# Attention weights transposed by DMA, a longer lead of the exponential, a written-out start and a tail in halves

**Profiler page.** One profiled execution on the slowest core, in us unless ns is written; L12 is line 12 of the kernel. 1 busy time (PEld: TensorE's weight loads), 2 busy tenths in 40 slices (PEclk: granted clock), 3 DMA queues, 4 the chain that ended last, 5 costly groups with the idle time before them and its releaser, 6 DMA issues.

```text
span 1293.0 us, 25254 instructions
## 1 busy us (share of the span) xinstructions
PE 1229.6 (95%) x8736; PEld 872.9 (68%) x8736; DVE 1109.4 (86%) x3322; ACT 1028.5 (80%) x1847; POOL 781.9 (60%) x621
## 2 busy tenths in 40 slices
PE   4879999999999999999999999999999999999993
PEld 3646666767667777776776776777677677667762
DVE  7769999999988888888888888888899999997755
ACT  4377887888788888878888888888889998998763
POOL 2426576556646646655664665566577767767753
PEclk9689999999999999999999999999999999999997
DMA  8822332243121212111111212211232233222311
GB/s 283 243 58 74 82 75 58 72 87 72 33 38 38 26 34 42 25 34 31 37 25 34 42 26 34 41 26 42 50 75 79 78 74 72 79 59 63 82 50 66
DMA packets 151952, 82.00 MB, mean 63 GB/s; under 512 B 108176, under 2 KB 144016, under 8 KB 151824
## 3 DMA queue, kind: packets, MB, share of 16 engines
q1 hardware_dynamic: 149520, 76.19, 25.2%
q10 hardware_dynamic: 2304, 4.20, 1.0%
HBM read 42.62 MB, written 12.58 MB: 43 GB/s over the span
## 4 chain that ended last, share of the span: by engine, by line
PE 86%; POOL 5%; DVE 4%; ACT 2%; issue 2%; DMA 1%; ACTq 0%; SPq 0%; POOLq 0%; DVEq 0%
PE f_bank L390 36%; PE f_bank L378 35%; PE xb L365 9%; PE xb L354 3%; PE s_bank L344 2%; PE f_bank L399 1%; POOL nrm L892 1%; POOL nrm L887 1%; POOL rs L876 1%; POOL x_lo L907 1%; POOL w_lo L911 1%; DVE x_store L738 1%; DVE mask L641 1%; DVE g_lo L727 1%; DMA attn_b_row<-in_L_gnn_attn_b 1%
## 5 line engine op out<-in xcount | busy, mean ns | idle before, releaser
L390 PE MATMUL f_bank<-w_hi,g_hi 128*128 128x256 bf16 x1536 | 418.6, 273 | 8.1 <-DVE x_store L733 3.1
L390 PE MATMUL f_bank<-w_lo,g_hi 128*128 128x256 bf16 x1536 | 418.6, 273 | 0.0
L390 PE MATMUL f_bank<-w_hi,g_lo 128*128 128x256 bf16 x1536 | 418.6, 273 | 0.0
L887 POOL TENSOR_TENSOR nrm<-nrm,g_row 128x1024 f32<-128x1024 f32 x48 | 113.8, 2371 | 341.0 <-DVE n_lo L721 341.0
L521 ACT ACTIVATE g_hi<-f_bank 128x512 bf16<-128x512 f32 x384 | 227.8, 593 | 108.2 <-PE f_bank L390 104.7
L513 ACT ACTIVATE f_bank<-f_bank,b_col 128x512 f32<-128x512 f32 x384 | 252.4, 657 | 76.6 <-PE f_bank L378 71.3
L378 PE MATMUL f_bank<-nt_hi,w_hi 128*128 128x512 f16 x768 | 293.0, 382 | 12.2 <-DVE g_lo L727 11.9
L378 PE MATMUL f_bank<-nt_lo,w_hi 128*128 128x512 f16 x768 | 292.9, 381 | 0.0
L378 PE MATMUL f_bank<-nt_hi,w_lo 128*128 128x512 f16 x768 | 292.9, 381 | 0.0
L727 DVE TENSOR_TENSOR g_lo<-f_bank,g_hi 128x512 bf16<-128x512 f32 x384 | 260.3, 678 | 25.7 <-ACT g_hi L521 24.6
L630 DVE SCALAR_TENSOR_TENSOR junk<-x_store,attn_row 128x256 f32<-128x256 f32 x384 | 239.1, 678 | 8.6 <-DMA attn_b_row<-in_L_gnn_attn_b 8.6
(11 more groups left out here) (66 smaller groups left out, 2111.8 us busy)
## 6 DMA issues: line engine op xcount, KB each, us to landing
x_store<-in_x SPq DMA_DIRECT2D x16, 512.0 KB, 5.0
stage<-in_adj SPq DMA_DIRECT2D x16, 512.0 KB, 3.9
mask<-mask_store SPq DMA_DIRECT2D x32, 256.0 KB, 2.7
stage<-in_x SPq DMA_DIRECT2D x16, 512.0 KB, 3.9
out<-stage SPq DMA_DIRECT2D x16, 512.0 KB, 2.9
x_store<-in_L_gnn_W SPq DMA_DIRECT2D x6, 1024.0 KB, 12.0
mask_store<-mask ACTq DMA_DIRECT2D x16, 256.0 KB, 3.3
g_row<-in_L_gnn_g SPq DMA_DIRECT2D x2, 384.0 KB, 11.6
```

What stands on the lines that cost most here:

```text
L390: mm = pe.matmul(f2_bank[:, t, :], a[q % 3][:, t * P:(t + 1) * P], b[:, l, c, :], start=(c == 0 and i == 0 and t % 2 == 0), stop=(c == FC ...
L887: pool.tensor_tensor(b, b, across(g1_row, layer(u)), ALU.mult).then_inc(s_hb1, 1)
```

**Timings so far.**

- median of three runs: 1294.67 us
- the profiled execution, its span: 1294.78 us, 1293.0 us
- TensorE busy: 1229.6 us (95%)
- VectorE busy: 1109.4 us (86%)
- ScalarE busy: 1028.5 us (80%)
- GpSimd busy: 781.9 us (60%)
- chain that ended last: PE, POOL, DVE: 86%, 5%, 4%

**Task.**

```python
mask = adj + eye(256) > 0
y = x
for l in range(3):
    si, sj = y @ attn_w[l, :256], y @ attn_w[l, 256:]
    s = leaky_relu(si[:, :, None] + sj[:, None, :] + attn_b[l], 0.2)
    attn = softmax(where(mask, s, -inf))
    h = layernorm(y + attn @ y, g1[l], beta1[l])
    ff = gelu(h @ W1[l] + b1[l]) @ W2[l] + b2[l]      # 256 -> 1024 -> 256
    y = layernorm(h + ff, g2[l], beta2[l])
out = layernorm_plain(x + y)
```

**Change tried.** The eight TensorE transposes a unit are gone. ScalarE rounds the exponentials in their own layout to `p_hi`, VectorE subtracts to `p_lo`, and two DMA transposes write `pt_hi` and `pt_lo`. Exponential, rounding and subtraction for unit u+3 now stand in iteration u (the exponential stood there before, the transposes, rounding and subtraction of unit u+2 beside it); `node_dots` moves from u+4 to u+5. The per-feature columns are loaded as rows and transposed once by TensorE. The order of the start and of iterations 0 to 2 is written out on each engine; the loop starts at 3. The last unit is summed, normalised and stored in two halves with fused passes.

```diff
-            def p_transposes(w):
-                pe.wait_ge(s_exp, T * (w + 1))
...
-                        mm = pe.transpose(xb_pt[:, t // R, c, (t % R) * P:(t % R + 1) * P],
-                                          e1[:, t, c * P:(c + 1) * P], ident[:])
             def p_high(w):
-                act.wait_ge(s_pt, w + 1)
+                act.wait_ge(s_exp, T * (w + 1))
                 if w > 0:
-                    act.wait_ge(s_agg, G * w)
-                act.activation(pt_hi[:].rearrange("p g c i -> p (g c i)"), xb[:], ACT.Identity).then_inc(s_pthi, 1)
+                    act.wait_ge(s_pthi, 16 * w)
+                act.activation(p_hi[:], e1[:].rearrange("p t n -> p (t n)"), ACT.Identity).then_inc(s_phi, 1)
             def p_low(w):
...
+                dve.tensor_tensor(p_lo[:], e1[:].rearrange("p t n -> p (t n)"), p_hi[:], ALU.subtract)\
+                   .then_inc(s_plo, 1)
+            def transpose_p_high(w):
+                if w > 0:
+                    sp.wait_ge(s_agg, G * w)
+                sp.wait_ge(s_phi, w + 1)
+                sp.dma_start(pt_hi[:].rearrange("p t c n -> p (t c) n"), p_hi[:], transpose=True).then_inc(s_pthi, 16)
...
             def aggregate(w, g):
                 if g == 0:
-                    pe.wait_ge(s_ptlo, w + 1)
+                    if w > 0:
+                        pe.wait_ge(s_y, T * w)
+                    pe.wait_ge(s_pthi, 16 * (w + 1))
+                    pe.wait_ge(s_ptlo, 16 * (w + 1))
# SyncE, the start and the loop's step
+            load_adj(0)
             load_x(0)
+            load_attn()
             load_x(1)
+            load_columns()
             load_adj(1)
+            load_adj(2)
             load_w1(0)
             load_x(2)
+            transpose_p_high(0)
+            load_x(3)
+            store_mask(0)
+            transpose_p_low(0)
+            load_adj(3)
             load_w2(0)
...
+                if u + 3 < U:
+                    transpose_p_high(u + 3)
+                    transpose_p_low(u + 3)
# TensorE, the loop
+                if front:
+                    scores(u + 4)
                 hidden(u, 3)
                 project(u, 0)
                 hidden(u, 4)
-                if agg_:
-                    p_transposes(u + 2)
                 project(u, 1)
                 hidden(u, 5)
-                project(u, 2)
-                hidden(u, 6)
                 if agg_:
                     aggregate(u + 2, 0)
-                project(u, 3)
+                project(u, 2)
                 if agg_:
                     aggregate(u + 2, 1)
-                if front:
-                    scores(u + 4)
+                hidden(u, 6)
+                project(u, 3)
                 hidden(u, 7)
                 project(u, 4)
# VectorE, the last unit
+            def last_centre(g):
...
+                    dve.scalar_tensor_tensor(z[:, t, :], z[:, t, :], mv[1][:, t, 0:1], g2_row[:, L - 1, :],
+                                             ALU.subtract, ALU.mult).then_inc(s_qt, 1)
+            def last_scale(g):
...
+                    dve.scalar_tensor_tensor(o[:, t, :], z[:, t, :], rs[1][:, t:t + 1], o[:, t, :],
+                                             ALU.mult, ALU.add).then_inc(s_ot, 1)
...
+            last_sum(0)
+            last_sum(1)
+            last_centre(0)
+            last_scale(0)
+            last_centre(1)
+            last_scale(1)
```

More of the change, by code:

```diff
@@ L209, in gnn_kernel @@
         s_norm3 = sem("s_norm3")
+        s_warm = sem("s_warm")
+        s_half = sem("s_half")
+        s_zt = sem("s_zt")
+        s_bnt = sem("s_bnt")
+        s_mvt = sem("s_mvt")
+        s_vet = sem("s_vet")
+        s_rst = sem("s_rst")
+        s_xt = sem("s_xt")
+        s_qt = sem("s_qt")
+        s_ot = sem("s_ot")
+        s_bno = sem("s_bno")
+        s_mvo = sem("s_mvo")
+        s_veo = sem("s_veo")
+        s_rso = sem("s_rso")
+        s_nmo = sem("s_nmo")
+        s_lastn = sem("s_lastn")
+        s_lasto = sem("s_lasto")
         def x_home(u):
@@ L261, in transpose_n, with transpose_n_low @@
                   .then_inc(s_nthi, 16)
+            def transpose_n_low(w):
+                if w >= 2:
+                    sp.wait_ge(s_f1, FC * (w - 1))
                 sp.wait_ge(s_nlo, w + 1)
@@ L307, in _ @@
-            row(attn_row[:, 1:L, :], attn_w[1:L].partition_broadcast(P), s_row)
-            row(g2_row[:], g2.partition_broadcast(P), s_row)
-            row(beta2_row[:], beta2.partition_broadcast(P), s_row)
-            load_x(4)
+            transpose_n_high(0)
+            transpose_p_low(1)
+            load_x(4)
+            transpose_n_low(0)
+            load_x(5)
+            load_rows()
+            transpose_p_high(2)
+            store_mask(2)
             load_adj(4)
-            for l in range(1, L):
-                load_w2(l)
@@ L314, in _ @@
-            transpose_n(0)
+            transpose_p_low(2)
+            load_late_rows()
+            transpose_n_high(1)
             load_adj(5)
+            store_mask(3)
+            transpose_n_low(1)
+            load_w2(1)
+            transpose_p_high(3)
+            transpose_p_low(3)
+            load_x(6)
+            load_adj(6)
+            store_mask(4)
+            transpose_n_high(2)
+            load_adj(7)
+            transpose_n_low(2)
+            transpose_p_high(4)
+            transpose_p_low(4)
@@ L317, in step @@
+            load_x(7)
+            transpose_n_high(3)
+            store_mask(5)
+            load_adj(8)
+            transpose_n_low(3)
+            store_mask(6)
+            transpose_p_high(5)
+            load_x(8)
+            load_w2(2)
+            store_mask(7)
+            transpose_p_low(5)
             def step(u):
@@ L405, in _ @@
             scores(1)
[L406 to L411, removed]
+            columns()
+            shift_through_w1(0)
+            scores(2)
+            aggregate(0, 0)
+            aggregate(0, 1)
             shift_through_w1(1)
-            scores(2)
-            p_transposes(1)
             shift_through_w1(2)
-            for g in range(G):
-                aggregate(1, g)
@@ L418, in _ @@
             scores(3)
-            pe.wait_ge(s_b1, 1)
+            aggregate(1, 0)
+            aggregate(1, 1)
+            pe.wait_ge(s_whi, 1)
             pe.wait_ge(s_w1lo, KD)
-            pe.wait_ge(s_w2lo, 1)
-            pe.wait_ge(s_whi, 2)
-            def iteration(u, prev, agg_, front):
+            hidden(0, 0)
+            hidden(0, 1)
+            scores(4)
+            pe.wait_ge(s_b1, L)
+            hidden(0, 2)
+            pe.wait_ge(s_whi, 2)
+            pe.wait_ge(s_w2lo, 1)
@@ new lines, in _ @@
+            project(0, 0)
+            hidden(0, 3)
+            project(0, 1)
+            hidden(0, 4)
+            project(0, 2)
+            hidden(0, 5)
+            project(0, 3)
+            aggregate(2, 0)
+            hidden(0, 6)
+            aggregate(2, 1)
+            project(0, 4)
+            hidden(0, 7)
+            project(0, 5)
+            hidden(1, 0)
+            project(0, 6)
+            hidden(1, 1)
+            project(0, 7)
+            hidden(1, 2)
+            scores(5)
@@ new lines, in _ @@
+            hidden(1, 3)
+            project(1, 0)
+            hidden(1, 4)
+            project(1, 1)
+            aggregate(3, 0)
+            hidden(1, 5)
+            project(1, 2)
+            hidden(1, 6)
+            project(1, 3)
+            aggregate(3, 1)
+            project(1, 4)
+            hidden(1, 7)
+            project(1, 5)
+            hidden(2, 0)
+            project(1, 6)
+            hidden(2, 1)
+            project(1, 7)
+            hidden(2, 2)
+            scores(6)
@@ L425, in iteration @@
+            hidden(2, 3)
+            project(2, 0)
+            hidden(2, 4)
+            project(2, 1)
+            aggregate(4, 0)
+            project(2, 2)
+            hidden(2, 5)
+            aggregate(4, 1)
+            hidden(2, 6)
+            project(2, 3)
+            hidden(2, 7)
+            project(2, 4)
+            def iteration(u, agg_, front):
                 hidden(u, 0)
-                if prev:
-                    project(u - 1, 5)
+                project(u - 1, 5)
                 hidden(u, 1)
-                if prev:
-                    project(u - 1, 6)
+                project(u - 1, 6)
@@ L457, in _ @@
                     pe.wait_ge(s_whi, 2 * L)
-                iteration(u, u > 0, u + 2 < U, u + 4 < U)
-            for c in range(5, FC):
-                project(U - 1, c)
+                iteration(u, u + 2 < U, u + 4 < U)
+            project(U - 1, 5)
+            project(U - 1, 6)
+            q = FC * (U - 1) + FC - 1
+            pe.wait_ge(s_glo, q + 1)
+            for t in range(T):
+                for i, (a, b) in enumerate(((g_hi, w2_hi), (g_hi, w2_lo), (g_lo, w2_hi))):
+                    mm = pe.matmul(f2_bank[:, t, :], a[q % 3][:, t * P:(t + 1) * P], b[:, L - 1, FC - 1, :],
```

(354 more changed lines are left out.)

239 lines of the change are left out of this document (126 added, 113 removed).

**Outcome.** The edit saved 1.1% of the run time.

The changed kernel takes 1280.18 us (median of four runs, 1275.3 to 1281.33) against 1294.07 us in the same session: a ratio of 0.9885, with a 95% interval of 0.9872 to 0.9898. That is 13.9 us won where about 67 us were forecast. The profiled execution has a span of 1279.3 us.

The account below looks back on a forecast made before the run. TensorE was taken to bound the steady part at 25.0 us a unit, with VectorE next. The sum was 1294.7 - 40 (transposes) + 5 (stalls) - 25 (start) - 7 (tail) = 1228 us, 8 times in 10 between 1208 and 1250.

Parts of the forecast that it names:

- The saving on TensorE: Steady units: taking eight weight transposes a unit off TensorE saves about 0.9 us a unit, 40 us over about 45 units.
- rounding down and subtracting are only moved: Weight split in each unit: ScalarE and VectorE still make one pass each after the move.
- 5 us given back to stalls: First layer: VectorE needs about 23.4 us a unit against a new unit of 24.1, so new stalls cost 5 us.
- VectorE was the next limit: Steady part: VectorE comes next after TensorE, busy 181.81 of 200 us, and 65.52 of 70 in 160 to 230 us.
- The start: Filling costs about 74 us; earlier loads, contiguous parameter loads and interleaved first three iterations win some 25; least certain term.
- The tail: Behind the last matmuls lie 19.4 us; two halves, with two passes fused away, save 7 us.
- The rival that was named, the DMA queue: Added transposes hold up the in-order DMA queue; TensorE waits 2 us a unit, about 1320 us; chance of slower 0.03.

Follow-up runs that it names:

- leaving the work out: Changed kernel with GpSimd's low part of x (from unit 6) and skip-term product (from unit 3) cut to one column in the loop: 1230.42 us, one run.

**Why the prediction was wrong.**

The main cause: the change took 1.14 us a unit off TensorE, but gathered work that can't run beside GpSimd's passes in VectorE's stretch between two units, from its last subtraction for the first product of one unit to the first of the next. GpSimd held VectorE up there by about 4 us a unit, and in the first two layers TensorE then waited about 1.3 us a unit for VectorE. Delaying GpSimd's pass on the low part of x until VectorE had finished that stretch, with nothing else altered, took the kernel from 1280.18 to 1236.89 us.

Of the 53 us that are missing against the forecast, 30 are in the units, 21 in the start and 3 in the tail.

- **The saving on TensorE was right, and a little small.** It was put at 0.9 us a unit from the 1.08 us that the eight transposes were busy. Where nothing else binds, in the third layer of the changed kernel, and everywhere from unit 5 to 43 with GpSimd held back, a full unit takes 23.90 us instead of 25.04: 1.14 us. From start to start the transposes took 0.87 us of TensorE's stream, as forecast. The other 0.27 us is a step between the two products that took 0.49 us once a unit before, where 0.22 is usual, and is gone; no run was made on its cause.

- **The step that failed: "rounding down and subtracting are only moved", with 5 us given back to stalls.** These stalls cost 39.6 us in units 6 to 33 alone: 708.7 us as changed, 669.1 with GpSimd held back. The number of passes is the same, but the move altered two things.
  - One operand changed its memory. Before, the subtraction for the weights read one tile in PSUM, where TensorE's results land, and one in SBUF, and took 1.23 us right beside GpSimd's pass of 2.14 us. After, it reads two SBUF tiles, and in units 4 to 10 it took 3.15 us beside a GpSimd pass of 2.32 us; the four-column addition of the row bias behind it took 2.31 us instead of 0.22 beside GpSimd's next pass. The Trainium skill states this rule in "SBUF — State Buffer", section "Who interferes with whom": a VectorE instruction with two SBUF inputs contends with a GpSimd instruction that reads SBUF, one with at most one SBUF input outside the 2-port modes does not. The trace agrees, with 3.15 against 1.23 us for the same subtraction. The row bias reads one tile and a column of scalars; whether it ran in a 2-port mode no trace here shows.
  - The order of VectorE and GpSimd changed. In units 11 to 32, most of the slow ones, the moved subtraction keeps its 1.21 us. There two of the four dot products, which read two SBUF tiles in both kernels, take 2.34 and 2.56 us instead of 0.42, because they now stand beside two GpSimd passes. Before, one dot was held up. So the operand's memory is not what costs in these units, and no run altered it alone.

  Either way VectorE loses about 4.0 us between the last subtraction of one unit and the first of the next: (3.15 - 1.22) + (2.31 - 0.22) or 2.34 + 2.56 - 2 * 0.42. The kernel before lost 2.1 us a unit in this way, and TensorE, the slower engine, did not wait for it.

- **Why 4 us of VectorE cost 1.3 us of TensorE.** TensorE can run ahead by the three PSUM banks of the first product. Two subtractions that free them stood 7.67 us apart, and a chunk then waited 1.23 us (20.2 us in 16 waits in 400 us). With the gap at 4.06 us there was no such wait at all in the steady units. So the unit grew to 23.90 + 1.3 to 1.4 = 25.25 to 25.30 us, above the 25.04 of before. The length of the gap is not all of it: the kernel before had one of 7.46 us in each unit, and no wait of TensorE is listed for it. There both halves of the aggregation, a chunk of the second product and the scores stood between the two chunks that needed these subtractions, and the chunks started 5.66 us apart. The change put the stretch between two units, where only a chunk of the second product and the scores part them: they start 4.44 us apart, 1.23 us of it the wait. No run put the stretch elsewhere, so what another place would win is not shown. TensorE's timelines have these chunks, before and then after:

```profile
618.17 0.38 PE L378 MATMUL f_bank<-nt_hi,w_hi 128*128 128x512 f16 x1
...
623.83 0.38 PE L378 MATMUL f_bank<-nt_hi,w_hi 128*128 128x512 f16 x1
```

```profile
632.44 0.38 PE L455 MATMUL f_bank<-nt_hi,w_hi 128*128 128x512 f16 x1
...
636.88 0.39 PE L455 MATMUL f_bank<-nt_hi,w_hi 128*128 128x512 f16 x1 [1.23 <-DVE g_lo L936]
```

- **The third layer escaped without any experiment.** By its trace, the final statistics stand before the last subtraction there, VectorE comes about 1.3 us later to its dots, GpSimd's pass on the low part of x starts only behind its own extra small operations, and no dot meets it: all take 0.41 to 0.42 us. The unit with more work was the faster one. No run tests this reading.

- **That VectorE was the next limit was right, the reason wrong.** The prediction compared VectorE's 23.4 us a unit with 24.1. With GpSimd held back VectorE is busy 20.9 us in a unit of the first layer with a mask and 19.5 us in one of the second; the busy time that was read as work held 2 us of waiting. And it was one stretch that bound, not the sum: in a slow unit of the second layer VectorE was still idle for 2.0 of 25.3 us.

- **The start was mis-sized: 25 us forecast, 3.8 us measured** (unit 6 begins at 223.6 instead of 227.4 us). The first activation came only 1.9 us earlier, and VectorE was busy 95.56 of 100 us from 80 to 180 us. Cutting GpSimd's passes of the start to one column, which leaves out work that the kernel needs, shortened the time from the first activation to that of unit 4 from 114.4 to 96.1 us. The prediction had looked at loads and at TensorE's granted clock (0.59 before and 0.61 after in 40 to 60 us) and not at the pair of VectorE and GpSimd. How much of these 18 us is VectorE being held up, and how much results of GpSimd that come sooner, is open.

- **The tail was mis-sized: 7 us forecast, 4.4 measured.** The halves stand: a sum over half the unit takes 0.69 us where a full-width pass took 1.24. But VectorE's order puts the final statistics of the unit before ahead of the last subtraction, and those wait for three GpSimd passes. VectorE's timeline of the changed kernel shows it:

```profile
1258.41 0.69 DVE L936 TENSOR_TENSOR g_lo<-f_bank,g_hi 128x512 bf16<-128x512 f32 x1 [1.92 <-ACT g_hi L659]
1261.78 1.41 DVE L915 BATCH_NORM_STATS2 bs<-stage 128x6 f32<-128x256 f32 x4 [2.68 <-POOL stage L1231]
...
1263.62 0.66 DVE L936 TENSOR_TENSOR g_lo<-f_bank,g_hi 128x512 bf16<-128x512 f32 x1
1265.20 0.69 DVE L1152 TENSOR_TENSOR x_store<-f_bank,nrm 128x512 f32<-128x512 f32 x1 [0.92 <-PE f_bank L595]
```

  What another order would win there wasn't tried.

- **The rival that was named, the DMA queue, is not it.** No wait of TensorE in the changed kernel is put down to a DMA transpose, and with GpSimd held back the same transposes run at a unit of 23.90 us and a DMA share of 0.30 to 0.37. The price of about 1320 us that the prediction gave this rival comes out only with the 40 us of the transposes taken off as well: 1294.7 - 40 - 25 - 7 + 48 * 2 = 1319.

With the one wait, the kernel stands at 1236.89 us, inside the range that was given for the change itself, but not by the forecast's sum. The start wins 7.7 us of 25 and the tail 4.4 of 7, and the units make up half of that shortfall: 45 us where the sum had 35.

**What to carry to other kernels.**

When an operand moves from PSUM to SBUF, or an operation to another place, count the SBUF inputs of the VectorE instruction and look which GpSimd passes it will stand beside: the subtraction took 1.23 us there with one SBUF input and 3.15 with two. Read a VectorE group's shortest instruction beside its mean; the difference times the count is an estimate of the waiting that the busy share counts as work, and it shows what room is really there. And where two engines shut each other out, a wait that orders them (the engine with slack goes second) can win as much as leaving the work out: 28 units took 669.1 us either way, and the one line won 43 us.

**What the runs showed of the hardware.**

VectorE and GpSimd shut each other out in both directions, and it goes by who comes first. GpSimd's pass on the new x takes 2.36 us where only subtractions that read PSUM run beside it, and 3.28 us where it starts 0.16 us behind VectorE's subtraction `n_lo`, which reads two SBUF tiles. By the timelines of the changed kernel:

```profile
517.37 1.22 DVE L930 TENSOR_TENSOR n_lo<-nrm,n_hi 128x1024 f16<-128x1024 f32 x1
517.53 3.28 POOL L1222 TENSOR_TENSOR x_store<-x_store,g_row 128x1024 f32<-128x1024 f32 x1 [2.56 <-DVE x_store L947]
1254.47 2.36 POOL L1222 TENSOR_TENSOR x_store<-x_store,g_row 128x1024 f32<-128x1024 f32 x1 [2.43 <-DVE x_store L947]
```

An operation on four columns is held up about as long as one on a thousand: behind a GpSimd pass the row bias took 2.31 us instead of 0.22, the subtraction over 1024 columns 3.15 instead of 1.22. The Trainium skill's sentence in "SBUF — State Buffer", section "Who interferes with whom", "Issue order, not op shape, decides who blocks", is what these numbers show.
